# Score products of 48 or 50 rows, one to each half of the array, and the causal masks in two half-size products

**Profiler page.** The page is one execution under the profiler, slowest core; times in us unless marked ns, Lnnn a source line. Parts: engine busy times, 40 slices in busy tenths (PEclk is TensorE's granted clock), DMA queues, the critical chain, the costliest instruction groups (busy, mean ns, idle before and its releaser), DMA issues. The chain is left out here.

```text
span 745.2 us, 12072 instructions; the slowest of 8 cores (733.1 to 745.2 us)
## 1 busy us (share of the span) xinstructions
PE 655.6 (88%) x4658; PEld 305.2 (41%) x4658; DVE 521.3 (70%) x809; ACT 417.1 (56%) x925; POOL 119.8 (16%) x146
## 2 busy tenths in 40 slices
PE   1717899999999999999999999998877679999498
PEld 0303545333353323333433334322265424556387
DVE  5767788888888888788878777834068498771154
ACT  1510664676647776666776767778714404555442
POOL 4692323111120101001101010021113300000000
PEclk9966999999999999999999999999969799999789
DMA  8698002000000400000000000000053920000260
GB/s 152 136 274 194 3 2 46 1 2 1 1 2 1 74 1 2 1 1 1 2 1 1 1 1 1 1 2 0 1 166 117 244 42 1 2 2 2 67 193 8
DMA packets 37960, 32.64 MB, mean 44 GB/s; under 512 B 7496, under 2 KB 37080, under 8 KB 37608
## 3 DMA queue, kind: packets, MB, share of 16 engines
q1 hardware_dynamic: 36240, 31.01, 17.3%
q10 hardware_dynamic: 1664, 0.86, 0.5%
HBM read 21.76 MB, written 9.96 MB: 43 GB/s over the span
## 5 line engine op out<-in xcount | busy, mean ns | idle before, releaser
L868 DVE TENSOR_REDUCE a_part_max<-psum 128x2 f32<-128x1024 f32 (+2 forms) x336 | 380.2, 1170 | 83.5 <-PE psum L689 44.4
L803 ACT ACTIVATE a_probs<-psum 128x512 f32<-128x512 f32 (+8 forms) x768 | 342.1, 516 | 172.5 <-PE psum L737 116.0
L683 PE MATMUL psum<-ks,qs 128*128 128x512 bf16 (+3 forms) x640 | 164.1, 354 | 21.4 <-DVE values L274 19.1
L737 PE MATMUL psum<-qs,ks 128*128 128x512 bf16 (+3 forms) x640 | 174.1, 350 | 8.7 <-ACT a_probs L803 7.7
L757 PE MATMUL psum<-a_probs,values 128*9 128x512 f32 (+15 forms) x1792 | 172.9, 460 | 0.7 <-POOL a_probs L835 0.5
L683 PEld LDWEIGHTS psum<-ks,qs 128*128 128x128 bf16 x640 | 52.1, 99 | 128.4 <-issue 58.0
L737 PEld LDWEIGHTS psum<-qs,ks 128*128 128x128 bf16 x640 | 59.4, 99 | 107.2 <-ACT a_probs L803 68.6
L835 POOL TENSOR_SCALAR_AFFINE_SELECT a_probs<-a_probs 128x512 f32<-128x512 f32 x64 | 40.8, 637 | 244.7 <-ACT a_probs L803 244.7
L757 PEld LDWEIGHTS psum<-a_probs,values 128*9 128x9 f32 x1792 | 26.6, 88 | 47.4 <-issue 30.8
L897 DVE RECIPROCAL a_rden<-psum 128x16 f32<-128x16 f32 (+1 forms) x20 | 4.9, 247 | 55.6 <-PE psum L700 55.5
L683 PE MATMUL psum<-ks,qs_own 128*128 128x512 bf16 x96 | 30.4, 399 | 11.6 <-issue 5.9
(11 more groups left out here) (208 smaller groups left out, 565.8 us busy)
## 6 DMA issues: line engine op xcount, KB each, us to landing
ks<-parts SPq DMA_DIRECT2D x16, 384.0 KB, 6.5
parts<-p_parts SPq DMA_DIRECT2D x8, 384.0 KB, 6.4
qs<-parts SPq DMA_DIRECT2D x8, 384.0 KB, 6.7
parts<-p_parts SPq DMA_DIRECT2D x8, 256.0 KB, 6.7
tables<-in_tables SPq DMA_DIRECT2D x1, 2048.0 KB, 8.6
parts<-parts SPq DMA_DIRECT2D x4, 384.0 KB, 3.8
moe_raw<-in_wg SPq DMA_DIRECT2D x8, 192.0 KB, 4.8
moe_raw<-in_wu SPq DMA_DIRECT2D x8, 192.0 KB, 4.7
```

The source lines that it names most:

```text
L683: ins = pe.matmul(ps[:, bank + half, m * w:(m + 1) * w], qs[:, half, place(cq), 2 * j + pr, i * P:(i + 1) * P], ks[:, 2 * j + pr, kc * CH: ...
L737: ins = pe.matmul(bank[:, m, skip:W], ks[:, 2 * j + pr, t * P:(t + 1) * P], qs[:, half, place(cq), 2 * j + pr, skip:W], start=(m == 0), st ...
L803: act.activation(probs[:, k % RING, half, prs[0]:prs[-1] + 1, skip:W], ps[:, bank_of(b), :].rearrange("p (h q) -> p h q", h=HB)[:, :, skip:W],
L868: dve.tensor_reduce(part_max[:, b, :, kc].rearrange("p (h m i) -> p h m i", h=2, m=2)[:, :, prs[0]:prs[-1] + 1, i], ps[:, bank:bank + 2, 0 ...
```

**Old kernel.**

| | before |
|---|---|
| time, median of 2 runs | 751.04 us (750.77 to 751.31) |
| the profiled execution's own time | 747.02 us |
| its span, slowest core (core 4) | 745.2 us |
| spans of the 8 cores | 733.1 to 745.2 us |
| TensorE busy | 655.6 us (88%), 4658 matmuls |
| VectorE busy | 521.3 us (70%) |
| ScalarE busy | 417.1 us (56%) |
| GpSimd busy | 119.8 us (16%) |
| mean granted TensorE clock, core 4 | 0.954 |

**Task.**

```python
def _L0_attn_ref(x, Wqkv, bqkv, Wout, bout):     # first layer, 16 heads of 8
    q, k, v = (qkv[:, :, 0], qkv[:, :, 1], qkv[:, :, 2])
    softmax_scale = 1.0 / np.sqrt(D)
    scores = jnp.einsum('bthd,bshd->bhts', q, k * softmax_scale)
    causal_mask = jnp.triu(jnp.full((S, S), -10000.0, dtype=scores.dtype), 1)
    scores = scores + causal_mask
    attention = jax.nn.softmax(scores, axis=-1)
    context = jnp.einsum('bhts,bshd->bthd', attention, v)
...
def _attention(x, wq, wk, wv, wo):               # second layer, 16 heads of 8
...
    scores = jnp.einsum('bhqd,bhkd->bhqk', q, k) * scale
    scores = jnp.where(causal, -jnp.inf, scores)
    attn = jax.nn.softmax(scores, axis=-1)
    out = jnp.einsum('bhqk,bhkd->bhqd', attn, v)
...
x = x + _L0_attn_ref(xn, ...) + _L0_ffn_ref(xn, ...)
x = x + _L1_attn_ref(xn, ...) + _L1_ffn_ref(xn, ...)
```

**Modification.** Each score product now takes only the rows of its half: 48 for the maxima, 50 for the second pass (48 and the two rows of negated maxima). The query buffer no longer holds zeros nor each query twice; in the same size it holds all four chunks, which are all staged in the front, and the fill with zeros, the later loads and their waits are gone. In a max unit the order is now product by product, and in each the two halves. A mask of 128 rows is added by two products of 64 rows, one over the first 64 token rows of the table and one over the other; identity and mask tables come from DRAM, laid out so that either half of the partitions holds both parts. The planning model counts the columns of both score products at half their time. The diff, cut to its core:

```diff
+SHIFT_ROWS = 2
...
-            sp.dma_start(ks[64 * half + SCORE_ROWS:64 * half + 64], ones).then_inc(ones_placed, 16)
+            sp.dma_start(ks[64 * half + SCORE_ROWS:64 * half + SCORE_ROWS + SHIFT_ROWS], ones).then_inc(ones_placed, 16)
...
-            if u == 0:
-
-                sp.wait_ge(rows_set, 1)
-            else:
+            if u > 0:
                 n, y = (u - 1) // 2, (u - 1) % 2
                 columns = slice(n * CH, (n + 1) * CH)
                 sp.wait_ge(stored[y], STORED * (n + 1))
                 if y:
                     stage_parts(sp, rows_of[1], parts_dram[1, :, :, columns], n, k_staged[n])
-                elif n < 2:
+                else:
                     stage_parts(sp, rows_of[0], parts_dram[0, :, :, columns], n, q_staged[n])
...
-        ch.then(pool.memset(c["future"][:], 0.0))
-        ch.then(pool.affine_select(out=c["future"][:], in_=c["future"][:], compare_op=ALU.is_ge, fill=MASKED,
-                                   base=0, pattern=[[-1, P]], channel_multiplier=1))
-        pool.memset(qs[:].rearrange("p b s a t -> p (b s a t)").bitcast(F32), 0.0).then_inc(rows_set, 1)
-        pool.wait_ge(rows_set, 1)
...
-            pe += columns * PE_NS + PASS_NS
+            pe += columns * (PE_NS / 2 if kind == "max" else PE_NS) + PASS_NS
...
-            at_unit = unit_ready(place_free()) if first else NEVER
+            at_unit = unit_ready() if first else NEVER
...
-                pe = now + columns * PE_NS + PASS_NS
+                pe = now + columns * PE_NS / 2 + PASS_NS
...
+    def rows(half, shifted):
+
+        return slice(64 * half, 64 * half + SCORE_ROWS + (SHIFT_ROWS if shifted else 0))
...
-                    for half in range(2):
-                        for m, pr in enumerate(prs):
+                    for m, pr in enumerate(prs):
+                        for half in range(2):
                             ins = pe.matmul(ps[:, bank + half, m * w:(m + 1) * w],
-                                            qs[:, half, place(cq), 2 * j + pr, i * P:(i + 1) * P],
-                                            ks[:, 2 * j + pr, kc * CH:kc * CH + w], start=(m == 0), stop=masked is None,
-                                            skip_group_check=True)
+                                            qs[rows(half, False), cq, 2 * j + pr, i * P:(i + 1) * P],
+                                            ks[rows(half, False), 2 * j + pr, kc * CH:kc * CH + w],
+                                            start=(m == 0), stop=masked is None, skip_group_check=True)
                     if masked is not None:
-                        for half in range(2):
-                            ins = pe.matmul(ps[:, bank + half, 0:len(prs) * w].rearrange("p (m w) -> p m w", w=w)[:, :, masked:],
-                                            identb[:], late_columns(i, kc, w - masked).rearrange("p (m w) -> p m w", m=1)
-                                            .to_broadcast([P, len(prs), w - masked]),
-                                            start=False, stop=True, skip_group_check=True)
+                        for part in range(2):
+                            for half in range(2):
+                                these = slice(64 * half, 64 * half + 64)
+                                hidden = late_columns(these, part, i, kc, w - masked)
+                                ins = pe.matmul(ps[:, bank + half, 0:len(prs) * w].rearrange("p (m w) -> p m w", w=w)[:, :, masked:],
+                                                c["rows64"][these, part], hidden.rearrange("p (m w) -> p m w", m=1)
+                                                .to_broadcast([64, len(prs), w - masked]),
+                                                start=False, stop=part == 1, skip_group_check=True)
...
-                    ins = pe.matmul(bank[:, m, skip:W], ks[:, 2 * j + pr, t * P:(t + 1) * P],
-                                    qs[:, half, place(cq), 2 * j + pr, skip:W],
+                    ins = pe.matmul(bank[:, m, skip:W], ks[rows(half, True), 2 * j + pr, t * P:(t + 1) * P],
+                                    qs[rows(half, True), cq, 2 * j + pr, skip:W],
                                     start=(m == 0), stop=not (masked and late_rows), skip_group_check=True)
                 if masked and late_rows:
-                    ins = pe.matmul(bank[:, :, skip:skip + masked], identb[:], late_rows(HB),
-                                    start=False, stop=True, skip_group_check=True)
+                    these = slice(64 * half, 64 * half + 64)
+                    for part in range(2):
+                        ins = pe.matmul(bank[:, :, skip:skip + masked], c["rows64"][these, part], late_rows(these, part, HB),
+                                        start=False, stop=part == 1, skip_group_check=True)
                 ins.then_inc(scored, 1)
...
-            qs = w0.sb("qs", [P, 2, 2, H // 2, CH], BF16)
+            qs = w0.sb("qs", [P, NC, H // 2, CH], BF16)
...
+                      (c["rows64"][:], a["rows64"]), (c["future"][:], a["future"]),
...
-            def more_queries(sp, n):
-
-                stage_parts(sp, rows_in(qs)[0], parts_dram[0, :, :, n * CH:(n + 1) * CH], n, q_staged[0][n])
-                for half in range(2):
-                    rows = slice(64 * half + SCORE_ROWS, 64 * half + SCORE_ROWS + 2)
-                    sp.dma_start(qs[rows, half, n % 2], a["zeros"]).then_inc(q_staged[0][n], 16)
-                if n == NC - 1:
-                    sp.dma_start(norms.g1[:], a["g1"].partition_broadcast(P)).then_inc(norms.g1_in, 16)
-                    sp.dma_start(pick[:], a["pick"]).then_inc(first_in, 16)
-                    sp.dma_start(wf[:], a["softmax_weights"].rearrange("p (n d) -> p n d", n=5)).then_inc(first_in, 16)
+            def next_layer_loads(sp):
+                sp.dma_start(norms.g1[:], a["g1"].partition_broadcast(P)).then_inc(norms.g1_in, 16)
+                sp.dma_start(pick[:], a["pick"]).then_inc(first_in, 16)
+                sp.dma_start(wf[:], a["softmax_weights"].rearrange("p (n d) -> p n d", n=5)).then_inc(first_in, 16)
...
-                qs = e1.sb("qs_own", [P, 2, 1, H // 2, OWN], BF16)
-                late_columns, late_rows = e1.sb("late_columns", [P, OWN * OT * OT], BF16), e1.sb("late_rows", [P, 2 * OK], BF16)
+                qs = e1.sb("qs_own", [P, 1, H // 2, OWN], BF16)
+                late_columns, late_rows = e1.sb("late_columns", [P, 2, OWN * OT * OT], BF16), e1.sb("late_rows", [P, 2, 2 * OK], BF16)
...
+def by_halves(rows):
+
+    return np.tile(rows.reshape(2, P // 2, -1).transpose(1, 0, 2), (2, 1, 1))
...
+             "rows64": by_halves(np.eye(P)).astype(BF16_NP),
+             "future": by_halves(np.where(np.arange(P)[None] > np.arange(P)[:, None], MASKED, 0.0)).astype(BF16_NP),
+             "ones": np.ones((SHIFT_ROWS, H // 2, S), BF16_NP)}
```

More of the change, by code:

```diff
@@ L123, in layer0_front @@
     x_landed = [core.sem(f"l0_x_landed{n}") for n in range(NC)]
-    w_landed, landed, ones_placed, const_made, rows_set, ones_set = (
-        core.sem(f"l0_{n}") for n in ("w_landed", "landed", "ones_placed", "const_made", "rows_set", "ones_set"))
+    w_landed, landed, ones_placed, const_made, ones_set = (
+        core.sem(f"l0_{n}") for n in ("w_landed", "landed", "ones_placed", "const_made", "ones_set"))
     chain, var_ready, root_ready, tok_ready, transposed, cols_moved, biased = (
@@ L433, in take_network @@
             self.events.append(("network", len(self.ring) - 1))
-        def place_free():
-            cq = jobs[first[0][0]][0]
-            return 0 if cq < 2 else moved.get((cq - 1) * NQ - 1, NEVER - STAGE_NS) + STAGE_NS
         def unit_ready(at=0):
@@ L537 @@
 ACT_NS, ACT_COLUMN_NS, DVE_NS, DVE_COLUMN_NS = 51, 1 / 1.2, 62, 1 / 0.96
-SEEN_NS, MASK_NS, MAXIMA_NS, SQUARE_NS, STAGE_NS, TURN_NS, GAP_NS = 120, 900, 5000, 2000, 6000, 4000, 400
+SEEN_NS, MASK_NS, MAXIMA_NS, SQUARE_NS, TURN_NS, GAP_NS = 120, 900, 5000, 2000, 4000, 400
 EVERY = Plan(CH,
@@ L555, with attention @@
                 [(kind, 0, None) for kind in ("sums", "applied", "turned", "output")])
-def attention(nc, core, ps, tag, plan, c, qs, ks, values, masks, wo, base, out, q_staged, k_staged, more_queries=None,
+def attention(nc, core, ps, tag, plan, c, qs, ks, values, masks, wo, base, out, q_staged, k_staged, more_loads=None,
               before=None, base_ready=None, network=None, others=None, aside=None):
@@ L613, in attention @@
     diagonal = {} if late_rows else {k: i for i, k in enumerate(k for k, (_, g) in enumerate(groups) if g[2])}
-    def place(cq):
-        return cq % qs.shape[2]
+    def rows(half, shifted):
+        return slice(64 * half, 64 * half + SCORE_ROWS + (SHIFT_ROWS if shifted else 0))
     def slot(u):
@@ L639, in _ @@
                 before["sync"](sp)
-            freed = []
+            if more_loads:
+                more_loads(sp)
             for kind, e in events:
@@ L648, in _ @@
                         row = 64 * half + SCORE_ROWS
```

(39 more changed lines are left out.)

**Forecast.** The prediction took TensorE to bound the first layer's attention before the change and VectorE after it. Its terms: 751 - 48 - 5 + 2 = 700 us, within 676 to 738 us.

**Effect.** The kernel now needs 0.81% more time.

| | before | changed |
|---|---|---|
| time, median | 749.5 us (17 runs) | 755.32 us (18 runs) |
| ratio of times | 1 | 1.0081, 95% interval 1.0057 to 1.0105 |
| the profiled execution's own time | 747.02 us | 758.06 us |
| its span, slowest core | 745.2 us | 756.3 us |
| TensorE busy, matmuls | 655.6 us, 4658 | 635.9 us, 5042 |

The kernel became 0.8% slower. TensorE's busy time fell only by 20 us, and its granted clock is lower on all cores.

What follows compares the result with a forecast made beforehand.

Steps and rivals of the forecast that it cites:

- half-row products overlap: Score products: two neighbours of different halves stream side by side into their two banks, against 0.22 us for each before.
- the maxima alone free 0.4 us of each round of 2.6 us: First layer's attention loop: pairing the maxima's products frees 0.4 us per round of about 2.6 us, more than VectorE's idle sixth.
- The way out to the slow side: Whole kernel: half-row products don't overlap, doubled mask products add 30.8 us, about 780 us; slower by over 2%: chance 0.08.
- VectorE at 94% then sets the pace from 78 to 500 us: First layer's attention: VectorE becomes the bound at 94% busy, saving 5.7 us in 50, 48 us in 422 us.
- the end of the layer gives nothing: End of the first layer: no gain, as TensorE has 38.89 us of work in 50 and ScalarE paces it.
- 5 us off the second layer: Second layer: TensorE at 19.81 of 20 us, but small pieces and doubled mask products, so only 5 us less.
- 2 us more in the front: Front: all queries load at once instead of two chunks, less one fill, for 2 us more.

**Why the prediction was wrong.**

**Main cause.** The first layer's attention runs as 16 jobs, numbered 0 to 15, each for one chunk of queries and four heads; jobs 16 to 19 are those of the second layer. The products pair up as forecast, but the change also tells the model that fixes TensorE's order that score products cost half their columns, and the order made so leaves VectorE and ScalarE waiting at the borders between jobs. With that count alone put back in full the kernel took 717.41 us instead of 755.32, 4.0% faster than before (ratio 0.9597): 38 us, which turn the gain into a loss. That the order costs this is shown; that it costs it at the borders is read from the traces, and holds for the first layer, while in the second layer (9.1 us of the 38) order and clock were not told apart. A part of the first layer's 21.0 us is also the clock (10.2 us at 1.2 GHz between jobs 0 and 14, against 3.4) and work that the changed order moved forward out of the last job. The second cause is the granted clock: with the last job's second pass alone put back to 128 rows the kernel took 744.44 us, about 11 us less.

**That half-row products overlap: right.** A pair of 512-column products takes 0.22 us where two took 0.43. The forecast went on to say that even the maxima alone free 0.4 us of each round of 2.6 us; that was too much. With the maxima alone by halves a full round took 2.70 us instead of 2.81, since each switch between half-row and full-row products cost about 0.1 us, and the kernel took 733.82 us. The Trainium skill, "TensorE: Matmul & The Clock Gate", section Part 3, says that products in distinct row groups run concurrently; the trace agrees, with pairs that stand under one start time. The way out to the slow side, no overlap and doubled masks for 780 us, did not come: the masks took 10 us more of TensorE's busy time (30.8 to 40.7), not 30.8, and with the count put back the kernel that has them is 4% faster.

**That VectorE at 94% then sets the pace from 78 to 500 us, for 48 us less: this step failed.** In regular rounds (from one set of eight value products to the next) it nearly holds (2.36 us of 2.59 in the changed kernel, 91%), and within jobs 4 to 14 the time fell by 44.8 us (342.7 to 297.9). But VectorE's busy time over an average stretch was taken for a pace that it keeps through, without asking what the fixed order does at a job's border. There the second pass can't start before the next job's maxima are reduced, transposed and written by DMA. In the changed kernel the second pass of a job runs out first, the gaps between the jobs' exponentials grew from 20.6 to 49.8 us (between jobs 11 and 12 from 4.5 to 12.5), and VectorE still idled 55.5 us of 349.1 from job 4 to job 14, 16% where the forecast allowed 6%. From job 0 to job 14 only 9.8 us were left of the 48 (401.1 to 391.3). With the count in full the gaps are 19.1 us, VectorE idles 42.2 us, and the stretch from job 0 to job 14 takes 370.3 us, 30.8 us less than before: that, and not 48, is what the pairing gave here under the better order.

**That the end of the layer gives nothing: missed, it cost 9.5 us.** The last job has no maxima left, and the forecast let ScalarE pace it at an unchanged clock. In the changed kernel it spent 51.2 of 55.5 us at 1.2 GHz; with its score products over 128 rows, 3.4 of 40.8 us. The Trainium skill, "TensorE: Matmul & The Clock Gate", section Part 1, says that the gate goes by how busy the array has been recently. The trace doesn't bear that out if busy is read as the share of time with a product in flight: at 18.68 us of 20 the clock stayed low in the changed kernel, and at 16.73 of 20 it stayed full with full rows, though the low clock itself lengthens the products and so raises the first share. What differs between the two kernels is that with full rows the pairs don't overlap and the score products use all rows; which of the two counts was not separated.

**5 us off the second layer: wrong sign under this order.** Its jobs 17 to 19 took 61.6 us instead of 55.5, with 20.7 us at the lower clock where there had been none. With the count in full they took 52.5 us, so the 3 us of gain were there to be had.

**2 us more in the front: right in size.** The end of job 0 moved from 85.4 to 86.9 us.

Added up, medians of the cores: +1.5 up to job 0, -9.8 to job 14, +9.5 in the last job, +6.1 in jobs 17 to 19, and -0.5 in what lies between and behind, make +6.8, by which the median span rose (738.1 to 744.9).

**What to carry to other kernels.**

When an engine's order is fixed by a model, a change of the work changes the order too: run it once with the old order before judging it. Take the gain of a faster engine from the borders between stages as well as from the regular rounds, since a pass that runs ahead only waits there. Products that use a part of the array pay best next to others of the same shape: here each change of shape cost about 0.1 us. When products are made to use less of TensorE's array, look at the granted clock of each stretch: here the last job lost more to 1.2 GHz than the halved products could give it.

**What was not expected of the hardware.**

- TensorE stayed at the lower clock for 51.2 us on end while busy for 17.16 and 18.68 us in two stretches of 20 us, with score products on 50 rows in overlapping pairs and value products on 128 rows by 9 columns. With score products on 128 rows one after the other it kept 1.00 at 84% busy (16.73 of 20 us).
- In the middle of the attention, with maxima between them, the same half-row products ran at a clock of 1.00 (45.84 us busy of 50), so half the rows alone don't bring the clock down.
- The last job in full rows took 40.8 us under the changed order and 46.0 us in the kernel before, each with 3.4 us at the lower clock. The changed order isn't the poorer one in this job, but it also has less to do there: the feed-forward network's last products, done in this job in the kernel before, lie ahead of it, and TensorE is busy for 33.3 us of it instead of 39.8.
- A maximum's product and a second-pass product, from different passes and to different banks, overlap as well as two of one unit (both start at 305.17 us).
